# Plain f32 products placed side by side, the types' maximum taken by VectorE's transposes, and a second softmax in halves

**Profile.** How to read it: one execution, slowest core, us unless ns; L and a number is a source line. 1 busy time by engine, 2 the same in 40 slices (tenths; PEclk the granted TensorE clock), 3 DMA queues, 4 the chain that set the end, 5 groups by cost and what they waited for, 6 DMA issues and landing times.

```text
span 66.4 us, 1162 instructions; the slowest of 8 cores (65.4 to 66.4 us)
## 1 busy us (share of the span) xinstructions
PE 58.9 (89%) x403; PEld 54.3 (82%) x403; DVE 41.1 (62%) x117; ACT 32.3 (49%) x68; POOL 27.0 (41%) x36
## 2 busy tenths in 40 slices
PE   3999299999999999999999999999999999998000
PEld 3997299899998877768889999989999999997000
DVE  1040369389985520205289319999889798699960
ACT  0800635037279591740844368620694488926500
POOL 5406060644539969000019999900003668002000
PEclk9999999999999999999999999999999999999995
DMA  0798999999999997100000000000000030180445
GB/s 0 184 156 214 263 293 296 269 353 365 321 308 296 234 205 280 67 0 0 0 10 0 0 5 0 0 0 0 0 0 10 0 118 0 48 307 10 165 163 156
DMA packets 4534, 8.46 MB, mean 127 GB/s; under 512 B 621, under 2 KB 3502, under 8 KB 4526
## 3 DMA queue, kind: packets, MB, share of 16 engines
q1 hardware_dynamic: 4160, 7.97, 39.8%
q10 hardware_dynamic: 366, 0.40, 2.5%
HBM read 6.79 MB, written 1.57 MB: 126 GB/s over the span
## 4 chain that ended last, share of the span: by engine, by line
PE 75%; DVE 9%; DMA 9%; issue 1%; ACT 1%; SPq 1%; DVEq 0%
PE row_ps L833 10%; PE row_ps L834 10%; PE row_ps L835 9%; DMA w1T_sb<-in_w21T_dram 9%; PE col_ps L944 8%; PE att_ps L931 5%; PE row_ps L854 3%; DVE res L678 3%; DVE stats L683 3%; PE col_ps L833 3%; PE row_ps L863 3%; PE row_ps L858 3%; PE col_ps L834 3%; PE col_ps L835 3%; PE col_ps L872 2%; PE col_ps L878 2%
## 5 line engine op out<-in xcount | busy, mean ns | idle before, releaser
L365 POOL TENSOR_TENSOR xb<-xb,wo_b_sb 128x384 f32<-128x384 f32 x8 | 8.4, 1094 | 8.1 <-DVE attn L617 8.1
L840 PE MATMUL col_ps<-ones 128*128 128x128 f32 x24 | 5.5, 428 | 1.0 <-DVE ones L529 1.0
L840 PEld LDWEIGHTS col_ps<-ones 128*128 128x128 f32 x24 | 5.2, 332 | 1.0 <-DVE ones L529 1.0
L374 POOL TENSOR_TENSOR rstd<-var_eps,minus_half 128x1 f32<-128x1 f32 x4 | 2.4, 609 | 8.8 <-DVE var_eps L699 8.8
L944 PE MATMUL col_ps<-attnT,y_sb 128*128 128x128 f32 x48 | 5.7, 275 | 0.0
L944 PEld LDWEIGHTS col_ps<-attnT,y_sb 128*128 128x128 f32 x48 | 5.6, 192 | 0.0
L437 ACT ACTIVATE expd<-masked,neg_max 128x64 f32<-128x64 f32 x8 | 2.7, 338 | 5.2 <-DVE neg_max L606 5.2
L407 ACT ACTIVATE y_sb<-row_ps 128x386 f32<-128x386 f32 x8 | 3.6, 491 | 3.3 <-PE row_ps L835 3.3
L352 POOL TENSOR_TENSOR gcn_lo<-gcn_sb,gcn_hi 128x384 fp32r<-128x384 f32 x3 | 3.5, 1174 | 3.9 <-ACT gcn_hi L415 3.9
L678 DVE TENSOR_TENSOR res<-row_ps,xb 128x384 f32<-128x384 f32 x8 | 4.5, 557 | 1.1 <-PE row_ps L984 0.5
L453 ACT ACTIVATE h_sb<-col_ps,gcn_b_sb 128x512 f32<-128x512 f32 x6 | 4.1, 688 | 1.9 <-PE col_ps L944 1.9
(11 more groups left out here) (122 smaller groups left out, 157.8 us busy)
## 6 DMA issues: line engine op xcount, KB each, us to landing
xb<-in_xn_dram SPq DMA_DIRECT2D x2, 768.0 KB, 14.5
out_dram<-normed SPq DMA_DIRECT2D x7, 192.0 KB, 2.0
xT_sb<-in_xT_dram SPq DMA_DIRECT2D x3, 256.0 KB, 7.5
xT_sb<-in_xT_dram SPq DMA_DIRECT2D x1, 768.0 KB, 10.0
w1T_sb<-in_w21T_dram SPq DMA_DIRECT2D x3, 192.0 KB, 6.0
gcn_sb<-in_gcn_w_dram SPq DMA_DIRECT2D x3, 192.0 KB, 7.6
normed<-in_w2n_dram SPq DMA_DIRECT2D x1, 576.0 KB, 8.6
wo_sb<-in_wo_w_dram SPq DMA_DIRECT2D x1, 576.0 KB, 12.5
```

The lines of the kernel that those rows point to most:

```text
L365: nc.gpsimd.tensor_tensor(xb[g][:, t, :], xb[g][:, t, :], wo_b_sb[:], ALU.add).then_inc(xb_ready, 1)
L840: nc.tensor.matmul(col_ps[:, 0, 0:P], ones[:], ones[:], start=True, stop=True)
```

**Starting point.**

- time, median of 3 runs: 68.14 us (67.67 to 69.26)
- the profiled execution: 68.21 us, span 66.4 us on the slowest core
- spans of the 8 cores: 65.4 to 66.4 us
- TensorE (PE) busy: 58.9 us, 89% of the span
- VectorE (DVE) busy: 41.1 us, 62%
- ScalarE (ACT) busy: 32.3 us, 49%
- GpSimd (POOL) busy: 27.0 us, 41%
- chain that ended last: PE 75%, DVE 9%, DMA 9%, issue 1%, ACT 1%

**Reference program.**

```python
x: (128, 64, 384) f32, adj: (128, 64, 64) int32, values 0 or 1 here
adj = dep_type_matrix != 0
dep_emb = dep_emb_table[dep_type_matrix]
hi_t = einsum('bid,de->bie', h, W1_w[:HID])[:, :, None, :] + einsum('bijd,de->bije', dep_emb, W1_w[HID:]) + W1_b
hj_t = einsum('bjd,de->bje', h, W2_w[:HID])[:, None, :, :] + einsum('bijd,de->bije', dep_emb, W2_w[HID:]) + W2_b
relevance = sum(hi_t * hj_t, axis=-1)
masked = where(adj, relevance, NEG)
A = softmax(masked, axis=2)
aggregated = einsum('bij,bjd->bid', A, h)
h_syn = relu(aggregated @ gcn_w + gcn_b)
out = h_syn @ Wo_w + Wo_b
return layernorm(x + out, axis=-1)
```

**Change tried.** The types' maximum loses its matmul: VectorE reduces each partition into column 0 of a zeroed 128x32 tile, turns four 32x32 squares into one row and reduces that. The constants' sum goes to a free part of `row_ps` and runs right before the first relevance; the second relevance runs right behind the aggregation of group 0, ahead of two y tiles. The second softmax adds the mask to the relevance first, and then takes the row term tile by tile, with a maximum for each two tiles. The second attention is written ahead of the statistics of tile 0.

```diff
-        c12_sum_ps = att_ps[:, TILES - 1, NODES:NODES + KC]
-        type_row_ps = att_ps[0:1, 0:2, NODES:P]
+        c12_sum_ps = row_ps[:, 0, YW:YW + KC]
...
+            nc.gpsimd.memset(type_cols[:], 0.0).then_inc(type_cols_zeroed, 1)
...
             def exp_part(g):
-                act.wait_ge(max_ready, g + 1)
                 for t in range(TILES):
+                    act.wait_ge(max_ready, 1 if g == 0 else 2 + t // 2)
...
+            nc.vector.tensor_reduce(type_cols[:, 0:1], adj_sb[:], AX.XYZ, ALU.max).then_inc(type_col_ready, 1)
+            dve.wait_ge(type_col_ready, 1)
+            for i in range(0, P, SQUARE):
+                nc.vector.transpose(type_rows[:, i:i + SQUARE], type_cols[i:i + SQUARE, :]).then_inc(type_row_ready, 1)
+            dve.wait_ge(type_row_ready, P // SQUARE)
+            nc.vector.tensor_reduce(type_all[:], type_rows[0:1, :], AX.X, ALU.max).then_inc(type_all_ready, 1)
             dve.wait_ge(c12_sum_done, 1)
             nc.vector.tensor_reduce(c1c2[:], c12_sum_ps, AX.X, ALU.add).then_inc(c1c2_ready, 1)
...
+            def max_part(masked_parts, tiles):
+                dve.wait_ge(masked_ready, masked_parts)
+                nc.vector.tensor_reduce(neg_max[:, tiles], masked[:, tiles, :], AX.X, ALU.max,
+                                        negate=True).then_inc(max_ready, 1)
...
+            def last_soft_part():
+
+                keep_part(1)
+                nc.vector.tensor_tensor(row_mask[:], rel_kept[:], neg_mask[:, 1], ALU.add).then_inc(soft_step, 1)
+                dve.wait_ge(y_ready, 2 * TILES)
+                nc.vector.tensor_scalar(row_term[:], y_sb[1][:, :, HID:HID + 1].rearrange("p t o -> p (t o)"), c1c2[:, 0:1],
+                                        None, ALU.add).then_inc(row_ready, 1)
+                dve.wait_ge(row_ready, 2)
+                dve.wait_ge(soft_step, 3)
+                dve.wait_ge(exp_done, TILES)
+                for t in range(TILES):
+                    nc.vector.scalar_tensor_tensor(out=masked[:, t, :], in0=adj_sb[:, 1, t, :], scalar=row_term[:, t:t + 1],
+                                                   in1=row_mask[:, t, :], op0=ALU.mult, op1=ALU.add).then_inc(masked_ready, 1)
+                    if t % 2 == 1:
+                        max_part(t + 2, slice(t - 1, t + 1))
...
             def layer_norm(n):
 
-                residual(n)
                 if n >= 1:
+                    residual(n)
                     aggregate(n - 1)
...
+            residual(0)
+            attn_part(1)
             layer_norm(0)
-            attn_part(1)
...
             z_chunk(0, 0)
-            constant_term()
             z_chunk(0, 1)
             z_chunk(0, 2)
             z_chunk(1, 0)
-            pe.wait_ge(c1c2_ready, 1)
-            types_to_row()
+            constant_term()
             rel_part(0)
             z_chunk(1, 1)
             z_chunk(1, 2)
+            pe.wait_ge(c1c2_ready, 1)
             y_tile(1, 0)
             y_tile(1, 1)
             h_part(0)
+            rel_part(1)
             y_tile(1, 2)
             y_tile(1, 3)
-
-            rel_part(1)
...
-            pe.wait_ge(y_ready, TILES * GROUPS)
             for t in range(TILES - 1):
+                pe.wait_ge(y_ready, TILES + t + 1)
                 out_tile(0, t)
+            pe.wait_ge(y_ready, 2 * TILES)
```

More of the change, by code:

```diff
@@ L130, in adj_resnorm_kernel @@
         shift = sb("shift", [P, TILES])
-        type_col = sb("type_col", [P, 1])
+        type_cols = sb("type_cols", [P, SQUARE])
+        type_rows = sb("type_rows", [SQUARE, P])
         type_all = sb("type_all", [1, 1])
@@ L207, in adj_resnorm_kernel @@
         soft_step = sem("soft_step")
+        kept_ready, masked_ready = sem("kept_ready"), sem("masked_ready")
         max_ready = sem("max_ready")
@@ L230, in adj_resnorm_kernel @@
         last_norm_done = sem("last_norm_done")
-        type_col_ready = sem("type_col_ready")
-        type_row_done = sem("type_row_done")
+        type_cols_zeroed, type_col_ready = sem("type_cols_zeroed"), sem("type_col_ready")
+        type_row_ready = sem("type_row_ready")
         type_all_ready = sem("type_all_ready")
@@ L594, in _, with keep_part @@
                                                op0=ALU.mult, op1=ALU.mult, accum_out=w2c1[:, c:c + 1]).then_inc(w2c1_ready, 1)
+            dve.wait_ge(adj_in, 16)
+            dve.wait_ge(type_cols_zeroed, 1)
+            nc.vector.tensor_reduce(type_cols[:, 0:1], adj_sb[:], AX.XYZ, ALU.max).then_inc(type_col_ready, 1)
[4 more added lines that the diff above has]
+            nc.vector.tensor_reduce(type_all[:], type_rows[0:1, :], AX.X, ALU.max).then_inc(type_all_ready, 1)
             dve.wait_ge(c12_sum_done, 1)
             nc.vector.tensor_reduce(c1c2[:], c12_sum_ps, AX.X, ALU.add).then_inc(c1c2_ready, 1)
-            dve.wait_ge(adj_in, 16)
-            nc.vector.tensor_reduce(type_col[:], adj_sb[:], AX.XYZ, ALU.max).then_inc(type_col_ready, 1)
-            def soft_part(g):
+            def keep_part(g):
                 dve.wait_ge(rel_done, g + 1)
[L602 to L606, removed]
+                nc.vector.tensor_tensor(rel_kept[:], att_ps[:, :, 0:NODES], adj_sb[:, g], ALU.mult).then_inc(kept_ready, 1)
+                dve.wait_ge(kept_ready, g + 1)
+            def max_part(masked_parts, tiles):
+                dve.wait_ge(masked_ready, masked_parts)
+                nc.vector.tensor_reduce(neg_max[:, tiles], masked[:, tiles, :], AX.X, ALU.max,
+                                        negate=True).then_inc(max_ready, 1)
             def attn_part(g):
@@ L628, in first_transpose, with first_soft_part @@
                                             attn[i:i + SQUARE, :, j:j + SQUARE]).then_inc(first_attnT_ready, 1)
-            def row_part(g):
-                dve.wait_ge(y_ready, TILES * (g + 1))
-                nc.vector.tensor_scalar(row_term[:], y_sb[g][:, :, HID:HID + 1].rearrange("p t o -> p (t o)"), c1c2[:, 0:1],
+            def first_soft_part():
+                dve.wait_ge(y_ready, TILES)
+                nc.vector.tensor_scalar(row_term[:], y_sb[0][:, :, HID:HID + 1].rearrange("p t o -> p (t o)"), c1c2[:, 0:1],
                                         None, ALU.add).then_inc(row_ready, 1)
-                dve.wait_ge(row_ready, g + 1)
-                nc.vector.tensor_tensor(row_kept[:], adj_sb[:, g],
+                dve.wait_ge(row_ready, 1)
+                nc.vector.tensor_tensor(row_kept[:], adj_sb[:, 0],
                                         row_term[:].rearrange("p (t o) -> p t o", o=1).to_broadcast([P, TILES, NODES]),
@@ L639, in row_part @@
                 dve.wait_ge(neg_mask_ready, 1)
-                dve.wait_ge(soft_step, 4 * g + 1)
-                nc.vector.tensor_tensor(row_mask[:], row_kept[:], neg_mask[:, g], ALU.add).then_inc(soft_step, 1)
+                dve.wait_ge(soft_step, 1)
+                nc.vector.tensor_tensor(row_mask[:], row_kept[:], neg_mask[:, 0], ALU.add).then_inc(soft_step, 1)
+                keep_part(0)
+                dve.wait_ge(soft_step, 2)
+                nc.vector.tensor_tensor(masked[:], rel_kept[:], row_mask[:], ALU.add).then_inc(masked_ready, 1)
+                max_part(1, slice(0, TILES))
+            def last_soft_part():
[12 more added lines that the diff above has]
+                        max_part(t + 2, slice(t - 1, t + 1))
             def h_split(g):
@@ L654, in _ @@
             dve.wait_ge(c1c2_ready, 1)
[L655 to L659, removed]
+            first_soft_part()
             dve.wait_ge(attn_zeroed, 1)
@@ L663, in _ @@
             h_split(0)
-            row_part(1)
-            soft_part(1)
+            last_soft_part()
             dve.wait_ge(type_all_ready, 1)
@@ L994, in constant_term @@
                 pe.wait_ge(w2c1_ready, KC)
+                pe.wait_ge(y_ready, 1)
                 nc.tensor.matmul(c12_sum_ps, ones[:], c12[:], start=True, stop=True).then_inc(c12_sum_done, 1)
[L997 to L1002, removed]
             y_by_chunk(0)
             z_chunk(0, 0)
-            constant_term()
             z_chunk(0, 1)
```

**After the run.** New time over old: 0.9906, so faster.

The changed kernel took 67.73 us (median of 21 runs), the kernel before 69.26 us in the same session. The ratio of the changed kernel to the one before is 0.9906, with a 95% interval of 0.9877 to 0.9936: 0.64 us less in 68.1, between 0.44 and 0.84 us.

The account below looks back on a forecast made before the run. TensorE was taken to bound the kernel where the change acts: 0.31 + 0.11 + 0.1 = 0.5 us gained there, less 0.1 us for VectorE, so 0.4 us in 68.14, or 67.75 us, between 67.2 and 68.4.

Parts of the forecast that it names:

- TensorE's queue bounds the kernel where the change acts: From the projections to the last output tiles TensorE waits hardly at all; shortening its queue without a wait gains 0.5 us.
- The types' matmul, 0.31 us: On TensorE's chain ahead of the first relevance: removing the types' matmul saves 0.31 us.
- The sum of the constants, 0.11 us: Beside the first relevance the constants' sum still costs its own 0.12 us, but the next product's extra 0.11 us falls away.
- The moved relevance, 0.1 us: Second relevance behind another plain f32 stage: one change of kind goes, saving an estimated 0.1 us on TensorE.
- The product behind the relevance read as 0.37 against 0.18 us: Product behind the second relevance on TensorE: read as 0.37 us against a usual 0.18, ground for a 0.1 us gain.
- VectorE gives 0.1 us back: Ahead of the second group's split VectorE runs about 0.2 us behind TensorE's shifted queue; 0.1 us is taken off the gain.
- The strongest way to the other side, a late second attention: Second softmax: small products and maxima delay attn to 50.6, TensorE stands 1.0 us before its transposes, time about 68.7 us.

Follow-up runs that it names:

- second session: The changed kernel as it is, against the kernel before on the same other chip: ratio 0.9924 (0.9887 to 0.9960), 0.52 us less.

**Why the time came near the prediction, and which of its terms were wrong.**

The prediction was a gain of 0.4 us, to 67.75 us within 67.2 to 68.4. Measured were a ratio of 0.9906 (0.64 us, 0.44 to 0.84) and in a second session 0.9924 (0.52 us, 0.27 to 0.77), and 67.73 us as the median of 21 runs. The kernel is faster because TensorE's queue ahead of the first relevance is 0.42 us shorter, by the types' matmul and by the slowed product behind the constants' sum. What failed are the two other terms of the sum, 0.1 us gained by the moved relevance and 0.1 us given back by VectorE. Neither exists, and they cancel, so it is luck that their sum came out at the 0.42 us of the queue. That the median of 21 runs lies within 0.02 us of the forecast is luck too: the forecast was counted from 68.14 us, the median of three runs, and the same kernel had a median of 69.26 us beside the changed one.

- **TensorE's queue bounds the kernel where the change acts: right, and this is the main cause.** The way from the first y piece to the first relevance fell from 15.45 to 15.03 us, and from 15.52 to 15.05 us in the mean of the eight cores. A second session gave 0.47 us less as the mean span of the cores whose mean granted clock was 0.972 or more. All of the gain that the traces show is on this way.
- **The types' matmul, 0.31 us: right.** With its removal alone the way was 15.15 us in the mean of the cores where nothing waited, against 15.46 us before. VectorE's reduction, four transposes and second reduction took 0.68, 0.90 and 0.27 us while it had nothing else to do.
- **The sum of the constants, 0.11 us: right.** With the sum alone put back among the z chunks, the changed kernel's way was 15.12 to 15.15 us on cores without another wait, 0.09 us more in the mean. By start times it costs 0.14 us among rounded products and makes the next product 0.09 us slower; right before the relevance it costs 0.12 us, which is 0.11 us less.
- **Left out: a wait on some cores.** Before the change, TensorE stood at the sum for VectorE's last constants on two of eight cores (15.65 and 15.77 us, 0.19 and 0.31 us over the mean of the others). The sum's late place frees them. This is 0.06 of the 0.47 us in the mean; the slowest core of that execution, which sets its time, did not wait.
- **The moved relevance, 0.1 us: wrong.** I took its slow exit for the price of a change between rounded and plain f32 products, so that a plain neighbour would save it. With the second half put back as before, the way from the first relevance to the first residual of the last group was 28.76 us against 28.74. TensorE came to the transposes 21.41 us behind the first relevance with the move and without it. In these runs the relevance pays on both sides, beside rounded products and beside the aggregation. By start times the product ahead of it, or the aggregation ahead of it, is longer by 0.27 - 0.18 = 0.09 us, and the first one behind it by 0.10 us. With the relevance ahead of the aggregation the two stages took the same 4.78 us as behind it. The Trainium skill says in TensorEngine Tiling (Array Packing), Key Properties, that a change of the tiling mode drains TensorE. The relevance writes 64 partitions at a time and the stages beside it 128, so its two sides agree with it. But the aggregation writes 128 and still slows the product behind it by 0.09 us (0.26 against 0.17), so a change of the mode is not all of it. No run here made the relevance 128 wide, and the cause stays open.
- **The product behind the relevance read as 0.37 against 0.18 us: misread.** That was the ground of the 0.1 us above. The chain's pieces hold modelled ends; by start times the two products are 0.28 and 0.18 us, an excess of 0.10 and not 0.19, and it is there after the change as well. The Trainium skill says in Perfetto Trace Analysis, Per-engine timelines, that the end of a matmul is estimated from its size. The trace agrees: starts are evenly 0.17 to 0.18 us apart where each product is listed with 0.34 us.
- **VectorE gives 0.1 us back: wrong.** VectorE does run behind, as forecast: the second attention ends 0.24 us later against TensorE's work, and the split of the second group starts 0.10 us later (25.18 us behind the first relevance against 25.08). But its first part is ready at 55.70 us, and the product that needs it stands behind the aggregation in TensorE's queue until 55.95 us, so nothing was lost.
- **The strongest way to the other side, a late second attention: did not come, but was near.** The price feared was a second attention so late that TensorE stands 1.0 us. The attention ends 0.42 us ahead of the transposes in the chain of waits, but TensorE must load it first, and only about 0.11 us were free. With one maximum in place of the halves the attention came 0.48 us later, TensorE stood 0.37 us, and the way behind the first relevance grew to 29.15 us, which takes back nearly the whole gain. The move and the halves together bring nothing (28.74 us against 28.76 without both): the halves only pay for the move.

What stays open is the rest of the first ratio: 0.64 us were measured and 0.47 are traced. The interval holds 0.47, the second session measured 0.52, and the start of y varies by over 1 us between the cores of one execution; nothing shows that the change moved it.

**What to carry to other kernels.**

On an engine that is busy all the time, a small product costs its own time and what it does to its neighbours; price it from start to start over the whole excursion, with and without it, since a chain with modelled ends books the cost at the wrong place. A slow neighbour does not say that it is the change of number format that costs: check that the slowdown falls with another neighbour before counting on a move. Where a move makes a later stage wait for a later input, what then repairs that stage is a cost of the move and not a gain.

**What the hardware showed that I had not expected.**

VectorE's casts of 128x512 f32 into the rounded format took 1.23 and 1.24 us in the changed kernel, core 5, while GpSimd ran its additions (35.95 to 44.39 us). With the relevance ahead of the aggregation the split of group 0 starts when those additions, 33.17 to 41.14 us there, are almost done. That timeline, VectorE on core 4:

```profile
39.85 0.43 DVE L677 CAST h_hi<-h_sb 128x512 fp32r<-128x512 f32 x1 [4.14 <-ACT h_sb L455]
40.31 1.37 DVE L681 TENSOR_TENSOR h_lo<-h_sb,h_hi 128x512 fp32r<-128x512 f32 x1
41.61 0.42 DVE L677 CAST h_hi<-h_sb 128x512 fp32r<-128x512 f32 x1
42.06 1.29 DVE L681 TENSOR_TENSOR h_lo<-h_sb,h_hi 128x512 fp32r<-128x512 f32 x2
```

The casts take 0.43 and 0.42 us, and what stretched is only the first difference, 1.37 us; on cores 2 and 3 it was the first cast instead (1.39 us) and the difference took 0.69. The split started 1.7 us later behind the first relevance (39.85 - 27.34 = 12.5 us against 40.87 - 30.10 = 10.8) and was over only 0.1 us later (16.0 against 15.9), so a delay that I had priced at 1 us of TensorE's time cost nothing. The Trainium skill says in SBUF — State Buffer, Who interferes with whom, that VectorE in a two-port mode, which a cast can enter, and GpSimd exclude each other for a whole instruction, and that a VectorE instruction with two SBUF inputs contends with GpSimd's reads. The durations agree in part: one instruction of the two was stretched on every core, but on six cores the first cast ran at full speed beside the additions.

A three-column product does share a neighbour's cost where a whole stage does not: the constants' sum took away the 0.09 us by which the relevance stretches the product ahead of it, while the aggregation, 24 products long, did not (2.77 us ahead of the relevance, 2.59 us plus 0.09 ahead of rounded products).
